# Tokenizer: attention weights spread by four 32-row tiles into four banks, the other products in two rings of two banks; scan and mixing in one program block

**Profile.** How to read it: one execution, slowest core, us unless ns; L and a number is a source line. 1 busy time by engine, 2 the same in 40 slices (tenths; PEclk the granted TensorE clock), 3 DMA queues, 4 the chain that set the end, 5 groups by cost and what they waited for, 6 DMA issues and landing times. The chain is left out here.

```text
span 721.4 us, 16744 instructions
## 1 busy us (share of the span) xinstructions
PE 626.1 (87%) x5322; PEld 331.8 (46%) x5322; DVE 564.7 (78%) x1090; ACT 455.6 (63%) x916; POOL 464.1 (64%) x445
## 2 busy tenths in 40 slices
PE   1599999999999999995379989997507999999995
PEld 1122222222222222221146656664307989899994
DVE  1178889888988898986248989999737888888883
ACT  0487777777777777760058777776305676666773
POOL 5836877988888888646510465556761666666666
PEclk9999999999999999997579999999858999999999
DMA  8033333333222222000176850110112222222210
GB/s 324 35 118 119 117 117 118 118 117 118 106 94 96 95 98 102 2 1 0 27 119 109 144 172 32 35 34 30 41 45 65 64 58 63 58 61 55 56 40 0
DMA packets 49061, 57.79 MB, mean 80 GB/s; under 512 B 31966, under 2 KB 44780, under 8 KB 46882
## 3 DMA queue, kind: packets, MB, share of 16 engines
q1 hardware_dynamic: 43410, 49.98, 23.1%
q0 software_dynamic: 5120, 6.84, 2.9%
q10 hardware_dynamic: 464, 0.13, 0.1%
HBM read 50.02 MB, written 10.28 MB: 84 GB/s over the span
## 5 line engine op out<-in xcount | busy, mean ns | idle before, releaser
L1701 POOL DMA_INDIRECT out<-orow,m_rows x96 | 107.5, 1120 | 74.6 <-ACT orow L1648 52.8
L629 PE MATMUL b_v<-x_px,w_kv 64*64 64x512 f32 x256 | 133.9, 607 | 0.0
L631 PE MATMUL b_k<-x_px,w_kv 64*64 64x512 f32 x256 | 133.9, 607 | 0.0
L630 PE MATMUL b_v<-x_px,w_kv 64*64 64x512 f32 x256 | 133.9, 607 | 0.0
L628 PE MATMUL b_k<-x_px,w_kv 64*64 64x512 f32 x256 | 133.9, 607 | 0.0
L1599 DVE TENSOR_TENSOR m_xs<-m_rows 128x768 f32<-128x768 f32 x96 | 91.5, 954 | 33.5 <-ACT m_rows L1629 15.3
L399 POOL TENSOR_TENSOR pre<-va 128x1024 f32<-128x1024 f32 x32 | 76.2, 2380 | 41.1 <-DVE va L485 40.9
L944 POOL DMA_INDIRECT rows_by_group<-r_pay,r_slot_i x64 | 70.8, 1106 | 43.3 <-DVE r_slot_i L1295 25.6
L378 POOL TENSOR_TENSOR half_px<-x_px 128x1024 f32<-128x1024 f32 x32 | 75.8, 2368 | 35.5 <-DMA x_px<-in_x 29.6
L485 DVE TENSOR_TENSOR va<-b_a,v_sb 128x512 f32<-128x512 f32 x128 | 84.9, 685 | 13.1 <-PE b_a L646 13.1
L471 DVE TENSOR_TENSOR qk<-b_k,q 128x512 f32<-128x512 f32 x128 | 86.7, 679 | 8.5 <-PE b_k L631 7.2
(11 more groups left out here) (234 smaller groups left out, 1578.7 us busy)
## 6 DMA issues: line engine op xcount, KB each, us to landing
x_px<-in_x SPq DMA_DIRECT2D x16, 2048.0 KB, 8.1
m_rows<-rows_by_group SPq DMA_DIRECT2D x96, 72.0 KB, 1.8
wt<-in_w2T SPq DMA_DIRECT2D x8, 512.0 KB
rows_by_group<-rows_by_group SPq DMA_DIRECT2D x1, 2286.0 KB, 10.1
out<-orow,m_rows POOLq DMA_INDIRECT x96, 2.4
rows_by_group<-r_pay,r_slot_i POOLq DMA_INDIRECT x64, 2.3
wt<-in_w2T SPq DMA_DIRECT2D x2, 256.0 KB
wt<-in_w2T SPq DMA_DIRECT2D x4, 128.0 KB
```

Source lines behind the costliest of these rows:

```text
L629: mm(b_v[i][HI, :], w_kv[LO, 1, LO], px(t, j, LO), start=True, stop=True)
L630: mm(b_v[i][LO, :], w_kv[HI, 1, HI], px(t, j, HI), start=True, stop=True)
L631: mm(b_k[i][HI, :], w_kv[HI, 0, HI], px(t, j, HI), start=True, stop=True).then_inc(done["kv_product"], 1)
L1701: nc.gpsimd.indirect_dma_start(out_d, bass.IndirectOffsetOnAxis(ap=rows[:, i, ID0:ID0 + 1].bitcast(I32), axis=0), orow[:, i, :], None, bou ...
```

**Starting point.**

- time, median of 3: 720.16 us (720.09 to 720.57)
- the profiled execution: 723.19 us, span 721.4 us
- PE busy: 626.1 us (87%)
- DVE busy: 564.7 us (78%)
- ACT busy: 455.6 us (63%)
- POOL busy: 464.1 us (64%)
- mean granted TensorE clock: 0.951
- the tokenizer's steady part: about 40 to 320 us of the span

**Task.**

```
x = features.reshape(b, c, h, s, w, s)                  # s = 4: blocks of 16 pixels
reduce_feats = x.mean((3, 5))...                        # a token is the mean of its 16 pixels
q = _ln(reduce_feats, ln_q_w, ln_q_b) @ Wq.T            # one query per token, 8 heads
kv = _ln(unf, ln_kv_w, ln_kv_b) @ Wkv.T                 # keys and values of every pixel
attn = softmax(einsum('bhpd,bhpnd->bhpn', q * scale, k))  # over the 16 pixels of the token
aggre = einsum('bhpn,bhpnd->bhpd', attn, v)
return reduce_feats + aggre @ proj_w.T + proj_b
```

**Patch.**

1. `spread` goes from 4 steps a tile (each four 64x64 products into two banks) to 2 (each four products of 32 rows x 128 columns, each into a bank of its own); `va_mul` from 8 multiplications of 512 columns to 4 of 1024.
2. `b_s` and `b_x` are gone. The scores take a turn in the ring of two banks of the keys (9 products a tile), the means, the squares, the query's moments and product and the output product take turns in that of the values (13 a tile). The softmax now works in an SBUF tile `sc`.
3. The order of the steps on all five engines is new, as is the order in which the chunks are taken.
4. Scan and mixing become one block: a wait on the tables, the scattered rows and the last logits stands in place of the block's end.

```diff
-ORDER = [0, 4, 2, 6, 1, 5, 3, 7]
+ORDER = [0, 2, 4, 6, 1, 3, 5, 7]
...
+    sc = sb("sc", [P, CH])
...
-    b_a = [bank(f"b_a{i}") for i in range(2)]
-    b_s, b_x = bank("b_s"), bank("b_x")
+    b_a = ctx.enter_context(nc.psum_tensor("b_a", [P, 4, CH], F32))
+    V_AT = (0, 1, 2, 4, 6, 7, 9, 10)
+    MEAN_AT, SQUARES_AT, MOMENTS_AT, PRODUCT_AT, OUT_AT, PER_TILE = 3, 5, 8, 11, 12, 13
+    def bank_k(t, n):
+        return b_k[((NCH + 1) * t + n) % 2]
+    def bank_v(period, at):
+        return b_v[(PER_TILE * period + at) % 2]
...
+        def va_mul(t, i):
+            v.wait_ge(done["a_spread"], 2 * t + i // 2 + 1)
+            v.wait_ge(done["v_copied"], NCH * t + 2 * i + 2)
+            if i % 2 == 0 and t > 0:
+                v.wait_ge(done["halved"], 2 * (t - 1) + i // 2 + 1)
+            c = 2 * (i % 2)
+            d.tensor_tensor(va[:, 2 * i:2 * i + 2, :], b_a[:, c:c + 2, :], v_sb[:, t % 2, 2 * i:2 * i + 2, :], ALU.mult).then_inc(done["va_ready"], 1)
...
-        for t in range(TILES + 4):
-            qk_mul(t - 2, 5)
-            va_mul(t - 3, 0)
...
+        for t in range(TILES + 3):
+            qk_mul(t - 1, 0)
+            shift_scores(t - 2)
+            qk_mul(t - 1, 1)
+            sum_exps(t - 2)
+            scale_exps(t - 2)
+            pool_last(t)
+            recip(t - 2)
+            qk_mul(t - 1, 2)
+            weigh(t - 2)
+            qk_mul(t - 1, 3)
+            kv_var(t - 1)
+            qk_mul(t - 1, 4)
+            va_mul(t - 2, 0)
+            va_mul(t - 2, 1)
+            qk_mul(t - 1, 5)
+            q_var(t)
+            qk_mul(t - 1, 6)
+            va_mul(t - 2, 2)
+            qk_mul(t - 1, 7)
+            va_mul(t - 2, 3)
+            q_scale(t)
+            scale_scores(t - 1)
+            finish(t - 3)
+            scores_max(t - 1)
...
+            if n == 1:
+                if t > 0:
+                    pe.wait_ge(done["scores_scaled"], t)
+            elif NCH * t + n > 1:
+                pe.wait_ge(done["qk_ready"], NCH * t + max(n - 1, 0))
+            if n == 0:
+                pe.wait_ge(done["q_scaled"], t + 1)
+            elif n == 1:
+                if t > 2:
+                    pe.wait_ge(done["h1_ready"], t - 2)
+                elif t > 0:
+                    pe.wait_ge(done["v_copied"], NCH * t)
+            elif n == 5:
+                pe.wait_ge(done["kv_var"], t + 1)
+            elif n == 7:
+                if live(t + 1):
+                    pe.wait_ge(done["q_var"], t + 2)
+            else:
+                pe.wait_ge(done["v_copied"], NCH * t + (1, 3, 4, None, 6)[n - 2])
...
-            mm(b_a[0][LO, :], e_sw[LO, lo, LO], a_sb[LO, :], start=True, stop=True)
-            mm(b_a[0][HI, :], e_sw[LO, lo, HI], a_sb[LO, :], start=True, stop=True)
-            mm(b_a[1][LO, :], e_sw[HI, hi, LO], a_sb[HI, :], start=True, stop=True)
-            mm(b_a[1][HI, :], e_sw[HI, hi, HI], a_sb[HI, :], start=True, stop=True).then_inc(done["a_spread"], 1)
+            if 4 * t + 2 * e > 0:
+                pe.wait_ge(done["va_ready"], 4 * t + 2 * e)
+            for c in range(4):
+                q = slice(32 * c, 32 * c + 32)
+                i = mm(b_a[:, c, :], e_sw[q, 2 * c + e, :], a_sb[q, :], start=True, stop=True)
+            i.then_inc(done["a_spread"], 1)
...
         for t in range(TILES + 4):
+            kv(t - 2, 6)
+            spread(t - 3, 1)
+            kv(t - 2, 7)
+            scores(t - 2, 0)
+            q_mm(t - 1)
+            scores(t - 2, 1)
+            out_mm(t - 4)
+            kv(t - 1, 0)
             kv(t - 1, 1)
+            kv(t - 1, 2)
             mean(t - 1)
-            kv(t - 1, 2)
-            spread(t - 3, 3)
             kv(t - 1, 3)
-            out_mm(t - 4)
+            square_sum(t - 1)
             kv(t - 1, 4)
-            square_sum(t - 1)
-            scores(t - 1, 0)
+            spread(t - 2, 0)
             kv(t - 1, 5)
-            spread(t - 2, 0)
-            kv(t - 1, 6)
             q_moments(t)
-            kv(t - 1, 7)
-            spread(t - 2, 1)
-            kv(t, 0)
-            scores(t - 1, 1)
-            q_mm(t)
-            spread(t - 2, 2)
...
-        sp.wait_ge(table, n)
-
         sp.wait_ge(filled, 32)
-        for q in range(2):
-            sp.wait_ge(scattered[q], 8 * NT)
+        table_loads[0] = n
...
-    block = ctx.enter_context(nc.Block(no_gpsimd_drain=True))
+    tables_ready, scattered, table, logits_kept, table_loads = routed
...
+        sp.wait_ge(tables_ready, 2)
+        for q in range(2):
+            sp.wait_ge(scattered[q], 8 * NT)
         for i in range(ROWS):
             load(0, i)
...
         act.preload_act_table_set("gelu_and_others")
+        act.wait_ge(table, table_loads)
+        act.wait_ge(tables_ready, 2)
...
+        pe.wait_ge(tables_ready, 2)
+        pe.wait_ge(logits_kept, 4 * CHN)
```

More of the change, by code:

```diff
@@ L263, in q_mean @@
                 act.wait_ge(done["q_scaled"], t)
-            a.activation(rq[:, :], b_x[:, 0:TOK], ACT.Square).then_inc(done["q_mean_sq"], 1)
+            a.activation(rq[:, :], bank_v(t - 1, MOMENTS_AT)[:, 0:TOK], ACT.Square).then_inc(done["q_mean_sq"], 1)
         def q_ln(t):
@@ L297, in kv_mean @@
                 act.wait_ge(done["kv_var"], t)
-            a.activation(msq[:, :], b_x[:, :], ACT.Square).then_inc(done["kv_mean_sq"], 1)
+            a.activation(msq[:, :], bank_v(t, MEAN_AT)[:, :], ACT.Square).then_inc(done["kv_mean_sq"], 1)
         def kv_clamp(t):
@@ L326, in copy_v @@
             if t > 1:
-                act.wait_ge(done["va_ready"], NCH * (t - 2) + n + 1)
-            a.activation(v_sb[:, t % 2, n, :], b_v[n % 2][:, :], ACT.Copy).then_inc(done["v_copied"], 1)
+                act.wait_ge(done["va_ready"], 4 * (t - 2) + n // 2 + 1)
+            a.activation(v_sb[:, t % 2, n, :], bank_v(t, V_AT[n])[:, :], ACT.Copy).then_inc(done["v_copied"], 1)
         def softmax_exp(t):
@@ L334, in softmax_exp @@
             act.wait_ge(done["scores_shifted"], 2 * t + 2)
-            a.activation(b_s[:, :], b_s[:, :], ACT.Exp).then_inc(done["exps"], 1)
+            a.activation(sc[:, :], sc[:, :], ACT.Exp).then_inc(done["exps"], 1)
         act.preload_act_table_set("natural_log_exp_and_others")
[L338 to L348, removed]
+        for t in range(TILES + 1):
+            square(t - 1, 3)
             kv_mean(t - 1)
-            copy_v(t - 1, 2)
-            square(t - 1, 3)
             copy_v(t - 1, 3)
-            pool_bias(t - 1)
-            copy_v(t - 1, 4)
             square(t, 0)
             pool_square(t)
+            copy_v(t - 1, 4)
             square(t, 1)
@@ L359, in _ @@
             kv_clamp(t - 1)
+            q_mean(t)
+            kv_ln(t - 1)
+            q_ln(t)
             copy_v(t - 1, 6)
-            q_mean(t)
+            kv_rstd(t - 1)
+            q_rstd(t)
+            copy_v(t - 1, 7)
+            square(t, 2)
+            q_final(t)
+            copy_v(t, 0)
+            pool_bias(t)
+            copy_v(t, 1)
+            softmax_exp(t - 1)
+            copy_v(t, 2)
     @block.gpsimd
@@ L393, in fold_rows @@
                 return
-            pool.wait_ge(done["va_ready"], NCH * t + 4 * e + 4)
+            pool.wait_ge(done["va_ready"], 4 * t + 2 * e + 2)
             v = va[:, 4 * e:4 * e + 4, :].rearrange("p j (h s w) -> p (j h) s w", s=S, w=HW)
@@ L431, in _ @@
         for t in range(TILES + 4):
-            halve(t, 0)
-            fold_row(t - 4, 0)
             fold_rows(t - 4, 1)
-            quarter(t, 0)
-            halve(t, 1)
             fold_row(t - 4, 1)
@@ L439, in _ @@
             fold_last(t - 4)
+            halve(t, 0)
+            halve(t, 1)
+            fold_rows(t - 3, 0)
+            fold_row(t - 3, 0)
+            quarter(t, 0)
             quarter(t, 1)
-            fold_rows(t - 3, 0)
     @block.vector
@@ L445, in _ @@
         d = nc.vector
-        def slot(n):
-            return 4 * (n // 4) + ORDER[n] // 2
         def pool_last(t):
@@ L470, in qk_mul @@
                 v.wait_ge(done["scores"], 2 * (t - 1) + n // 4 + 1)
-            d.tensor_tensor(qk[:, slot(n), :].rearrange("p (h s w) -> p h s w", s=S, w=HW),
-                            b_k[n % 2][:, :].rearrange("p (h s w) -> p h s w", s=S, w=HW),
+            d.tensor_tensor(qk[:, n, :].rearrange("p (h s w) -> p h s w", s=S, w=HW),
+                            bank_k(t, n)[:, :].rearrange("p (h s w) -> p h s w", s=S, w=HW),
                             q4[:, t % 2, 2 * j:2 * j + 2, :].rearrange("p h (o w) -> p h o w", o=1).broadcast_to([P, 2, S, HW]),
                             ALU.mult).then_inc(done["qk_ready"], 1)
-        def va_mul(t, n):
+        def va_mul(t, i):
             if not live(t):
                 return
[L480 to L485, removed]
+            v.wait_ge(done["a_spread"], 2 * t + i // 2 + 1)
[4 more added lines that the diff above has]
```

(133 more changed lines are left out.)

**Effect.** Slower: a run takes 4.8% more time than it did.

The changed kernel takes 755.57 us (753.99 to 756.76, 8 runs) against 720.36 us (719.73 to 722.62) of the kernel before on the same chip: a ratio of 1.048, 95% interval 1.0463 to 1.0497. It is 35 us slower. The forecast was 701 us.

What follows compares the result with a forecast made beforehand. The prediction took TensorE to bound the tokenizer's steady part, with VectorE close behind. From 720.2 us it took 17 (periods), 1 (tail) and 1 (block's end), giving 701 us, 693 to 710 in 8 of 10 cases.

Steps and rivals of the forecast that it cites:

- TensorE bounds the tokenizer: Tokenizer's steady part: TensorE is the limit, busy 60.00 of 60 us, with VectorE at 54.04 close behind.
- Four 32-row tiles with 128 columns run side by side: Weight spread in the tokenizer: the four 32-row tiles run together, the proviso for two steps of 0.86 us replacing four.
- VectorE needs 16.7 us a tile: Tokenizer: VectorE's 17.1 us a tile, less perhaps 0.4 us for four wide multiplications in place of eight.
- The spread saves 1.7 us a tile: TensorE in the tokenizer: four spread steps of 0.86 us become two, 1.7 us a tile less.
- shape changes: TensorE in the tokenizer: each change of tile shape costs about 0.1 us, some three more pairs adding 0.3 to 0.4.
- Waits of the two-bank rings: Tokenizer: TensorE and VectorE, with ScalarE between, hand over banks in rings of two, adding short waits of 0.2 to 0.3 us.
- The steady period 17.9 us: Tokenizer: time per tile falls from 19.0 us to about 17.9, TensorE's 17.6 plus short waits.
- Over 15.5 tiles, 17 us: Tokenizer: 1.1 us saved a tile over some 15.5 tiles gives 17 us.
- The tail gives 1 us: Tokenizer's end: fewer steps behind the last tile save perhaps 1 us.
- The joined block: Between last scatter and the mixing's first row load, 3.9 us: without the block's end about 1 us goes.
- Sum of the savings: Whole kernel: 17 us from the periods, 1 from the tail and 1 from the block's end, off 720.2 us.
- The rival named: Tokenizer: bank rings chain the engines, each tile waits 2 us, period 19.6, about 728 us; chance of slower 0.05.

**Why the prediction was wrong.**

The main cause of the 35 us is a step that the prediction did not price at all: the move of the softmax from a PSUM bank into an SBUF tile. It took VectorE's demand over from the kernel before, 17.1 us a tile, took 0.4 us off for the wide multiplications and put the move at nothing. In fact three softmax steps (the shift by the maximum, the second scaling and the weighing) now have two inputs in SBUF and collide with GpSimd's sums, which fill 45.70 of 60 us: 4.3 us more a tile. VectorE becomes the bound, and the mean period goes from 18.59 to 21.21 us. With the softmax alone put back into PSUM the kernel took 707.6 us, 48 us less; with the softmax left in SBUF and GpSimd's sums cut to an eighth, 698.2 us in one execution; and with the softmax alone moved to SBUF in the kernel before, 744.8 us in place of 720.0.

The Trainium skill has the rule behind this on its page "SBUF — State Buffer". By the section "Who interferes with whom", a VectorE instruction with two SBUF inputs contends with a GpSimd instruction that reads SBUF, and one with at most one SBUF input, outside the two-port modes, does not. By the section "SBUF: two separate sides", whichever of the two starts first holds the shared ports for its whole length while the other fully blocks. The traces agree: the weighings of 256 columns with two SBUF inputs grew to as much as 2.58 us from 0.41, the same with one input in PSUM never passed 433 ns, the sum over the softmax tile `sc` in SBUF kept its 0.69 us, and a scaling that began 1 us into a 2.4 us sum of GpSimd ended half a microsecond after that sum was due to end.

The other steps, judged by the kernel with the softmax back in PSUM (707.6 us), which is what the prediction in effect described:

- TensorE bounds the tokenizer. Right for that kernel: 59.97 of 60 us busy. Not for the changed one.
- Four 32-row tiles with 128 columns run side by side, each into its own bank. Right: a spread step's eight instructions take 1.07 us from their first start to the next product, where one after the other they would need 8 x 0.43.
- VectorE needs 16.7 us a tile. Right for that kernel: it is busy 183.06 of 200 us, which at its period of 18.23 us makes 16.7. The wide multiplications save 0.6 us of it (four of 1.22 us for eight of 0.685), where 0.4 was forecast.
- The spread saves 1.7 us a tile, less 0.3 to 0.4 for shape changes. Mis-sized. The timeline of that kernel:

```profile
182.05 0.64 PE L653 MATMUL b_k<-x_px,w_kv 64*64 64x512 f32 x1
182.53 0.59 PE L653 MATMUL b_k<-x_px,w_kv 64*64 64x512 f32 x1
183.07 1.14 PE L668 MATMUL b_a<-a_sb,e_sw 32*128 32x512 f32 x8
184.14 0.64 PE L653 MATMUL b_k<-x_px,w_kv 64*64 64x512 f32 x1
184.62 0.59 PE L653 MATMUL b_k<-x_px,w_kv 64*64 64x512 f32 x1
```

  Starts of one shape follow each other by 0.43 us. Going into the spread costs 0.54, the spread 1.07 for two rounds in place of 0.86, and the first product behind it 0.48: 0.11 + 0.21 + 0.05 = 0.37 us for a step of another shape, of which the prediction had seen only the first part. The old spread had the shape of its neighbours and paid it seldom. So two steps of 1.23 us replace four of 0.86, which saves 1.0 us and not 1.7. The Trainium skill, page "TensorEngine Tiling (Array Packing)", section "Key Properties", says that a change of tiling mode drains TensorE. The rows agree that something is lost around a change, 0.37 us a step here, but not all of it can be put down to the change: the two rounds within the spread have one shape and still start 0.53 us apart.
- Waits of the two-bank rings at 0.2 to 0.3 us. About right: one gap of 0.62 in place of 0.43 us a tile (a key bank that waits for VectorE), and no other that shows.
- The steady period 17.9 us. It is 18.22 (the second scaling starts at 105.38 and again at 123.60), against 18.98 before (the first one at 100.20 and 119.18), so 0.76 us less and not 1.1.
- Over 15.5 tiles, 17 us. Too much: in the kernel before, the first two periods and the last are short of the steady one (17.6, 18.2 and 15.2 us), so its mean is 18.59, against 18.11; 15 periods give 7.0 us.
- The tail gives 1 us. It gives 7.2: from the last tile's scaling to the scan's first DMA it is 25.8 us before and 18.6 with the change. In the old tail each tile still went through four short spreads and eight multiplications, one waiting for the other, much of it at a granted clock of 0.50 (which it is in the new tail too); now it is two spreads and four multiplications. That this is all of it was not tested apart.
- The joined block gives 1 us between last scatter and first row load. It gives 0.4 (3.87 to 3.44).
- Sum of the savings, 19 us. In the medians it is 12.4 (719.96 to 707.59). The two profiled executions lie 16.9 us apart: 7.0, 7.2 and 0.4, and 2.2 more from the start, the scan and the mixing. The profiled execution of the kernel before was itself 3 us above its median, for a reason that stays open, so the single terms are good to a few microseconds only.
- The rival named, a period lengthened by the bank rings to 19.6 us and 728 us in all, had the right side by the wrong mechanism: with every ring in place and the softmax in PSUM, TensorE was busy 59.97 of 60 us.

**What to carry to other kernels.**

When a change moves an operand of a VectorE instruction from PSUM to SBUF, count the SBUF inputs of each instruction that uses it and look at what GpSimd does meanwhile: with two such inputs beside a busy GpSimd, durations read from the old profile no longer hold. A bank that another product leaves idle at the right time can keep the operand in PSUM for nothing, here the one of the spread weights between two spreads, and that made the difference between 35 us lost and 12 us won. And before halving a TensorE step by another tile shape, charge what the other shape costs before, within and behind the step, 0.37 us here.

**What the runs showed of the hardware that was not expected.**

- The same two-input instruction of 256 columns took from 0.41 to 2.58 us in one run, while GpSimd's sums over the pixels slowed by an eighth in the stretch from 100 to 300 us (2.37 to 2.66 us).
- The same three instructions with two SBUF inputs cost 25 us in one order of the tokenizer and 48 in another, as they grew by 1.9 or by 4.3 us a tile (the kernels also differ in banks and in TensorE's work). The collisions lock into a rhythm: in the changed kernel the second scaling starts every 21.53 us from 96.10 to 160.70. The period behind that takes 22.7 us and holds a fall of the granted clock to 0.50 (TensorE had been busy 2.3 of the 4 us before); the weighings that had waited for GpSimd's second sum then run free of it, the second scaling meets the first sum in their place, and the next period takes 20.6.
